# Attention pooling in four column strips, products six steps ahead, biases as weight rows, and a new schedule of steps

### Which function is being tuned?

```python
e = jnp.stack([tbl_0[ids[:, 0]], ..., tbl_49[ids[:, 49]]], axis=1)      # (1024, 50, 300)

def _attn_pool(x, mask, w_a, b_a, w_b):
    score = jnp.exp((x @ w_a + b_a) @ w_b)
    score = jnp.where(mask == 0, PAD, score)
    p = jax.nn.softmax(score, axis=1)                                   # over the 50 features
    return jnp.einsum('bne,bn->be', x, p[..., 0])

mask = jnp.sign(jnp.sum(jnp.abs(x), axis=2))[..., None]
q1 = _attn_pool(x, mask, w1, b1, w2)
q2 = _attn_pool(x, mask, w3, b3, w4)
h = jnp.concatenate([q1, q2], axis=1) @ w5 + b5                         # (1024, 300)
f6 = h @ w6 + b6
iu, ju = jnp.triu_indices(E, k=1)
cross = h[:, iu] * h[:, ju] * (v @ v.T)[iu, ju]                         # (1024, 44850)
f7 = cross @ w7 + b7
out8 = jnp.concatenate([f6, f7], axis=1) @ w8 + b8
z = jnp.einsum('bu,bku->bk', out8, label_embedding)                     # 200 keys of 300
# then a small tower: [z, dense_ctx] @ W_top1, relu, @ W_top2, relu, @ W_top3
```

### Which lines change?

- Row tiles: one row tile of a half still holds two features of 64 samples, the other 24 hold eight features of 16 samples. Those 24 are pooled in six rounds of four matmuls with 32 weight columns, each in its own column strip of the array and its own 32 partitions of PSUM. `pm` shrinks from 3200 to 896 columns per partition; a maximum over features now takes in eight groups of partitions, so `maxima` grows from 6 to 16 dependent steps, and the subtraction of the maximum moves from ScalarE's bias to VectorE.
- Schedule: `JOIN`, `BESIDE`, `FROM` and `GAP` are new. The attention lies beside 290 steps (206 before), the program has 1009 steps (934), split steps begin at 286 (200).
- The spread and product of a step run six steps ahead of its sum (four before), with seven buffers of high and low parts (five) and five of key rows (six). VectorE makes all low parts of w7 until the first tile has ended, and each fourth after.
- The biases b5, b6, b8 are a further row of w5, w6, w8 against a row of ones, in place of a matmul of their own.

```diff
-XB = 5
-NXB = XT // XB
 XW = EMB + 1
+PARTS, PSAM = 4, 16
+ROUNDS = 6
+BLOCK = [0, 5, 9, 13, 17, 21, 25]
+NXB = len(BLOCK) - 1
...
-JOIN = [0, 82, 181, 216, 378, 445, 545, 579]
+JOIN = [0, 124, 200, 290, 364, 488, 564, 654]
 END = [j + KT for j in JOIN]
 NSTEP = max(END)
-FROM = 200
-LA = 4
-NF, NH = 6, 5
+FROM = 286
+LA = 6
+NF, NH = 6, 7
 NS = 4
...
-GAP = 8
+GAP = 9
 ZK = 5
 ZT = KEYS // ZK
-ZR = 6
+ZR = 5
 Z_RATE = {4: 2.8, 3: 2.8, 2: 1.9, 1: 0.9, 0: 5.0}
 TAIL, TOP, JOINS = 7, 4, 4
 H_UNITS = 3
-ATT_STEPS = 6
+ATT_STEPS = 16
 ROWS_FIRST = 22
-BESIDE = {**{n_: 20 for n_ in range(2, 6)}, **{n_: 11 for n_ in range(6, 16)}, 16: 8, 17: 8}
+BESIDE = {2: 34, 3: 34, 4: 34, 5: 28, **{n_: 18 for n_ in range(6, 10)}, **{n_: 12 for n_ in range(10, 16)}, 16: 8, 17: 8}
 BEGIN = {n_: sum(BESIDE[a] for a in range(2, n_)) for n_ in range(2, 19)}
...
 def on_pool(r):
-    return r % 4 != 3
+    return PAIR_BEGIN[SPLIT_PAIRS[r]] > END[0] and r % 4 != 3
 def low_counts(r):
-    return r + 1 - (r + 1) // 4, (r + 1) // 4
+    n = sum(on_pool(a) for a in range(r + 1))
+    return n, r + 1 - n
...
-        w8 = sb("w8", [CH, 6, EMB])
-        qT = sb("qT", [CH, 3, 2, P])
-        hT = qT[:, :, 0, :]
-        featT = qT[:, :, 1, :]
+        w8 = sb("w8", [CH + 1, 6, EMB])
+        qT = sb("qT", [CH + 1, 3, 2, P])
...
-        pm = sb("pm", [P, XT * 2 * HALF])
+        pm = sb("pm", [P, P + ROUNDS * PARTS * 2 * PSAM])
+        top += 10240
...
-                dve.wait_ge(att_step, n * ATT_STEPS + 2)
-                nc.vector.reduce_max(mx[:, :], es[:, :, :], AX.X).then_inc(att_step, 1)
-                dve.wait_ge(att_step, n * ATT_STEPS + 3)
-                nc.vector.tensor_copy(mxo[0:HALF, :], mx[HALF:P, :])
-                nc.vector.tensor_copy(mxo[HALF:P, :], mx[0:HALF, :]).then_inc(att_step, 1)
-                dve.wait_ge(att_step, n * ATT_STEPS + 4)
-                nc.vector.tensor_tensor(mxo[:, :], mx[:, :], mxo[:, :], ALU.max).then_inc(att_step, 1)
-                dve.wait_ge(att_step, n * ATT_STEPS + 5)
-                nc.vector.tensor_scalar(negmax[:, :], mxo[:, :], -1.0, None, ALU.mult).then_inc(att_step, 1)
+                dve.wait_ge(att_step, done + 2)
+                nc.vector.reduce_max(mx[:, :, :], rest, AX.X)
+                nc.vector.tensor_copy(lone[0:HALF, :], es[HALF:P, :, 0])
+                nc.vector.tensor_copy(lone[HALF:P, :], es[0:HALF, :, 0]).then_inc(att_step, 1)
+                dve.wait_ge(att_step, done + 3)
+                nc.vector.tensor_tensor(lone[:, :], lone[:, :], es[:, :, 0], ALU.max).then_inc(att_step, 1)
+                dve.wait_ge(att_step, done + 4)
+                lv = lone[:, :]
+                lv = bass.AP(lv.tensor, lv.offset, [lv.ap[0], [1, 2], [0, PARTS]])
+                nc.vector.copy_predicated(lone_at[:, :, :], mask[:, :, :], lv).then_inc(att_step, 1)
+                dve.wait_ge(att_step, done + 5)
+                nc.vector.tensor_tensor(mx[:, :, :], mx[:, :, :], lone_at[:, :, :], ALU.max).then_inc(att_step, 1)
+                dve.wait_ge(att_step, done + 6)
+                nc.vector.tensor_copy(mxo[0:HALF, :, :], mx[HALF:P, :, :])
+                nc.vector.tensor_copy(mxo[HALF:P, :, :], mx[0:HALF, :, :]).then_inc(att_step, 1)
+                dve.wait_ge(att_step, done + 7)
+                nc.vector.tensor_tensor(mx[:, :, :], mx[:, :, :], mxo[:, :, :], ALU.max).then_inc(att_step, 1)
+                dve.wait_ge(att_step, done + 8)
+                for a in range(4):
+                    b = a ^ 1
+                    last = nc.vector.tensor_copy(mxo[32 * a:32 * (a + 1), :, :], mx[32 * b:32 * (b + 1), :, :])
+                last.then_inc(att_step, 1)
+                dve.wait_ge(att_step, done + 9)
+                nc.vector.tensor_tensor(mx[:, :, :], mx[:, :, :], mxo[:, :, :], ALU.max).then_inc(att_step, 1)
+                dve.wait_ge(att_step, done + 10)
+                nc.vector.stream_shuffle(mxo[:, :, :], mx[:, :, :], [a ^ PSAM for a in range(32)]
+                                         ).then_inc(att_step, 1)
+                dve.wait_ge(att_step, done + 11)
+                nc.vector.tensor_tensor(mx[:, :, :], mx[:, :, :], mxo[:, :, :], ALU.max).then_inc(att_step, 1)
+                dve.wait_ge(att_step, done + 12)
+                nc.vector.tensor_scalar(negmax[:, :, :], mx[:, :, :], -1.0, None, ALU.mult).then_inc(att_step, 1)
+                dve.wait_ge(att_step, done + 13)
+                nc.vector.copy_predicated(neg_at[:, :, :], mask[:, :, :], negmax[:, :, :]).then_inc(att_step, 1)
+                dve.wait_ge(att_step, done + 14)
+                nc.vector.reduce_max(neg_lone[:, :], neg_at[:, :, :], AX.X).then_inc(att_step, 1)
+                dve.wait_ge(att_step, done + 15)
+                nv = negmax[:, :, :]
+                nv = bass.AP(nv.tensor, nv.offset, [nv.ap[0], [PARTS, 2], [1, PARTS], [0, ROUNDS]])
+                nc.vector.tensor_tensor(rest, rest, nv, ALU.add)
+                nc.vector.tensor_tensor(es[:, :, 0], es[:, :, 0], neg_lone[:, :], ALU.add).then_inc(att_step, 1)
...
-            def spread(n, part):
-                lo, hi = ((0, 7), (7, 13), (13, 19), (19, XT))[part]
-                if part == 0:
-                    dve.wait_ge(ew_done, n + 1)
-                    if n > 0:
-                        dve.wait_ge(pooled, n * NXB)
-                    else:
-                        dve.wait_ge(g_step, 2)
-                pv = pm[:, :].rearrange("p (t h b) -> p t h b", t=XT, h=2)[:, lo:hi, :, :]
-                e = ew[:, :, lo:hi]
-                ev = bass.AP(e.tensor, e.offset, [e.ap[0], [1, hi - lo], [XT, 2], [0, HALF]])
-                sv = sel[:, :]
-                sv = bass.AP(sv.tensor, sv.offset, [sv.ap[0], [0, hi - lo], [0, 2], [1, HALF]])
-                nc.vector.tensor_tensor(pv, ev, sv, ALU.mult).then_inc(pm_done, 1)
+            def spread(n):
+                dve.wait_ge(ew_done, n + 1)
+                if n > 0:
+                    dve.wait_ge(pooled, n * NXB)
+                e = ew[:, :, 0:1]
+                v = sel[:, 0:HALF]
+                nc.vector.tensor_tensor(
+                    pm[:, 0:P].rearrange("p (j h b) -> p j h b", j=PARTS, h=2),
+                    bass.AP(e.tensor, e.offset, [e.ap[0], [0, PARTS], [XT, 2], [0, PSAM]]),
+                    bass.AP(v.tensor, v.offset, [v.ap[0], [PSAM, PARTS], [0, 2], [1, PSAM]]),
+                    ALU.mult).then_inc(pm_done, 1)
+                e = ew[:, :, 1:2]
+                v = sel[:, HALF:HALF + PSAM]
+                nc.vector.tensor_tensor(
+                    pm[:, P:].rearrange("p (t h b) -> p t h b", h=2, b=PSAM),
+                    bass.AP(e.tensor, e.offset, [e.ap[0], [1, XT - 1], [XT, 2], [0, PSAM]]),
+                    bass.AP(v.tensor, v.offset, [v.ap[0], [0, XT - 1], [0, 2], [1, PSAM]]),
+                    ALU.mult).then_inc(pm_done, 1)
...
             def exp_weights(n):
                 act.wait_ge(att_step, (n + 1) * ATT_STEPS)
                 if n > 0:
-                    act.wait_ge(pm_done, n * 4)
-                for head in range(2):
-                    last = nc.scalar.activation(ew[:, head, :], es[:, head, :], ACT.Exp,
-                                                bias=negmax[:, head:head + 1])
-                last.then_inc(ew_done, 1)
+                    act.wait_ge(pm_done, n * 2)
+                nc.scalar.activation(ew[:, :, :], es[:, :, :], ACT.Exp).then_inc(ew_done, 1)
...
                 if j < 2:
-                    last = nc.scalar.activation(
-                        qT[:, :, :, j * HALF:(j + 1) * HALF],
-                        ps[0:CH, MISC, 0:3 * P].rearrange("p (c h b) -> p c h b", c=3, h=2), ACT.Copy)
+                    if j == 0:
+                        act.wait_ge(init_done, 7)
+                    for head in range(2):
+                        last = nc.scalar.activation(
+                            qT[0:CH, :, head, j * HALF:(j + 1) * HALF].rearrange("p c (j b) -> p c j b", b=PSAM),
+                            ps[0:CH, MISC, 0:3 * P].rearrange("p (c j h b) -> p h c j b", c=3, h=2, b=PSAM)[:, head],
+                            ACT.Copy)
...
-            def pool_rows(n, ts):
-                pmv = pm[:, :].rearrange("p (t m) -> p t m", t=XT)
-                for t in ts:
-                    if t == 0:
-                        pe.wait_ge(pm_done, n * 4 + 4)
+            def pool_rows(n, rounds):
+                parts = pm[:, P:].rearrange("p (t m) -> p t m", m=2 * PSAM)
+                for f in rounds:
+                    if f == 0:
+                        pe.wait_ge(pm_done, n * 2 + 2)
                         if n > 0:
                             pe.wait_ge(q_done, n)
-                    last = nc.tensor.matmul(ps[:, POOLED, 0:XW], pmv[:, t, :], x[:, n % 2, t, :],
-                                            start=(t == 0), stop=(t == XT - 1))
-                    if t % XB == XB - 1:
-                        last.then_inc(pooled, 1)
```

(156 more changed lines are left out.)

### What does the profiler show before the change?

The page is one execution under the profiler, slowest core; times in us unless marked ns, Lnnn a source line. Parts: engine busy times, 40 slices in busy tenths (PEclk is TensorE's granted clock), DMA queues, the critical chain, the costliest instruction groups (busy, mean ns, idle before and its releaser), DMA issues.

```text
span 2299.8 us, 33491 instructions
## 1 busy us (share of the span) xinstructions
PE 1930.1 (84%) x10311; PEld 1607.4 (70%) x10311; DVE 1633.2 (71%) x6023; ACT 810.9 (35%) x1919; POOL 1279.9 (56%) x1066
## 2 busy tenths in 40 slices
PE   1688999988999999999999999999999999994021
PEld 0456666666778888888888898888888877763011
DVE  5488888888523344478868847877884598786967
ACT  3244554444224444424444444344444200000000
POOL 7747677777118888818858867687888300000000
PEclk9789999999999999999999999999999999997555
DMA  6446555555225222267747736875772399797976
GB/s 195 136 143 205 166 164 162 157 159 162 58 65 174 71 75 76 71 223 270 268 150 270 266 115 223 281 253 184 271 274 89 119 340 335 287 351 256 396 272 257
DMA packets 135990, 459.29 MB, mean 200 GB/s; under 512 B 20931, under 2 KB 21227, under 8 KB 135684
## 3 DMA queue, kind: packets, MB, share of 16 engines
q1 hardware_dynamic: 116612, 395.70, 50.4%
q0 software_dynamic: 19200, 61.47, 9.5%
HBM read 457.08 MB, written 0.00 MB: 199 GB/s over the span
## 4 chain that ended last, share of the span: by engine, by line
PE 46%; issue 19%; POOL 16%; DVE 13%; ACT 4%; DMA 3%; SPq 0%; DVEq 0%; POOLq 0%; ACTq 0%
PE ps L1084 16%; PE ps L1073 9%; POOL crossL L540 7%; POOL w7L L546 6%; PE ps L927 6%; DVE junkv L568 5%; PE ps L1077 4%; PE ps L1047 4%; DVE full L639 3%; DMA w<-in_w 3%; PE ps L945 2%; POOL x L530 2%; ACT crossH L845 2%; DVE le L660 2%; PE ps L1012 2%
## 5 line engine op out<-in xcount | busy, mean ns | idle before, releaser
L540 POOL TENSOR_TENSOR crossL<-full,crossH 128x512 fp32r<-128x512 f32 x466 | 615.4, 1327 | 359.7 <-ACT crossH L845 311.9
L639 DVE SCALAR_TENSOR_TENSOR full<-ps,gate,wins 128x512 f32<-128x512 f32 (+3 forms) x803 | 490.1, 612 | 408.1 <-PE ps L1047 407.0
L660 DVE SCALAR_TENSOR_TENSOR le<-le,ps 128x300 f32<-128x300 f32 x1600 | 651.1, 458 | 32.9 <-PE ps L992 32.9
L1073 PE MATMUL ps<-w7H,crossH 128*128 128x300 f32 x1864 | 542.0, 309 | 67.9 <-POOL w7L L546 66.9
L1084 PE MATMUL ps<-w,full 128*128 128x300 f32 x1952 | 583.8, 427 | 10.8 <-DMA w<-in_w 10.5
L1073 PE MATMUL ps<-w7L,crossH 128*128 128x300 f32 x1864 | 526.3, 300 | 0.0
L530 POOL DMA_INDIRECT x<-in_table,idx x400 | 411.2, 1028 | 123.8 <-issue 114.6
L845 ACT ACTIVATE crossH<-full 128x512 fp32r<-128x512 f32 x466 | 294.8, 633 | 495.9 <-DVE full L639 426.4
L1073 PEld LDWEIGHTS ps<-w7H,crossH 128*128 128x128 f32 x1864 | 350.8, 188 | 119.1 <-POOL w7L L546 115.2
L1047 PE MATMUL ps<-hT,pick 128*128 128x512 f32 (+3 forms) x951 | 406.4, 431 | 28.6 <-DVE full L639 19.8
L1084 PEld LDWEIGHTS ps<-w,full 128*128 128x128 f32 x1952 | 351.0, 193 | 105.3 <-DMA w<-in_w 15.7
(11 more groups left out here) (82 smaller groups left out, 1133.8 us busy)
## 6 DMA issues: line engine op xcount, KB each, us to landing
le<-in_le SPq DMA_DIRECT2D x320, 750.0 KB, 5.0
w<-in_w SPq DMA_DIRECT2D x468, 300.0 KB, 4.3
x<-in_table,idx POOLq DMA_INDIRECT x400, 3.1
stage<-in_pick SPq DMA_DIRECT2D x1, 1438.0 KB, 6.1
w<-in_w SPq DMA_DIRECT2D x2, 703.1 KB
pm<-in_vi SPq DMA_DIRECT2D x1, 710.0 KB, 4.7
pm<-in_vj SPq DMA_DIRECT2D x1, 710.0 KB, 6.6
wt<-in_wt SPq DMA_DIRECT2D x1, 512.0 KB
```

Of the source, the lines that this page charges most:

```text
L540: nc.gpsimd.tensor_tensor(crossL[:, p % NH, 0:n], full[:, p % NF, 0:n], crossH[:, p % NH, 0:n].bitcast(f32), ALU.subtract).then_inc(low, 1)
L639: last = nc.vector.scalar_tensor_tensor(full[:, p % NF, cols(n, w)].rearrange("p (t b) -> p t b", b=P), ps[:, ABANK + p % 2, cols(n, w)].r ...
L660: last = nc.vector.scalar_tensor_tensor(le[:, c % ZR, k % ZK, :], le[:, c % ZR, k % ZK, :], 1.0, ps[:, OUT8, 0:EMB], ALU.mult, ALU.mult, a ...
L1073: nc.tensor.matmul(ps[:, ACC + SLOT[t], 0:EMB], crossH[:, s % NH, cols(n, 1)], w, start=False, stop=False)
```

### How fast was the old version?

| | before |
|---|---|
| median of 3 runs | 2298.73 us (2297.61 to 2299.07) |
| time of the profiled execution | 2301.55 us |
| its span in the profile | 2299.8 us |
| PE busy | 1930.1 us (84%) |
| DVE busy | 1633.2 us (71%) |
| POOL busy | 1279.9 us (56%) |
| ACT busy | 810.9 us (35%) |
| 0 to 60 us: PE, DVE, POOL busy | 8.5, 34.5, 42.7 us |
| 120 to 480 us: PE, DVE, POOL busy | 330.7, 310.5, 251.5 us |
| 700 to 900 us: PE, DVE, POOL busy | 187.2, 82.2, 174.0 us |
| 2150 to 2300 us: PE, DVE busy, granted TensorE clock | 23.7, 118.2 us, 0.50 |

### What did the forecast say?

VectorE was taken to set the pace during attention, TensorE close behind. Attention ending at 673 us, 1335 us of other steps and 213 us of keys sum to 2221, plus a little for new stalls: 2228 us, range 2180 to 2290.

### What happened to the run time?

About level: a run takes 0.43% more time than it did.

The changed kernel takes 2307.43 us (median of 4, 2305.8 to 2311.9) against 2298.17 us before: a ratio of 1.0043, interval 1.0026 to 1.0061, so a little slower. The prediction was 2228 us and faster.

The account below looks back on a forecast made before the run.

Parts of the forecast that it names:

- What the change removes from TensorE: Attention pooling on TensorE: a half's 25 matmuls become seven passes if strips run side by side; 15 us before.
- The start-up: Stage before the attention steps: no term for a change in it; the attention was to end near 673 us.
- VectorE sets the pace while the attention runs, and a half costs it the same: Attention stage: scores 24.6 us a half; `pm` falls from 3.8 to about 1 us, small instructions take 2.7 us back.
- 84 more steps beside the attention for 25 us: Attention stage: 290 steps instead of 206, so 84 more narrow products on VectorE, some 25 us.
- The deeper lookahead helps only where none run: Steps after the attention: VectorE needs about 2.25 us a step with key scores; deeper lookahead helps only without them.
- 1335 us for the other steps: Steps after the attention: 2294 tile-steps instead of 2485, fewer split steps giving 26 us back; 1335 us from about 1432.
- 213 us of keys behind the steps stay: End of the kernel, after the steps: the last two tiles' keys stay at 213 us.
- The strongest way to the other side: Attention: maxima and pooling drain both engines, some 5 us for each of 14 halves; 2320 us; chance of slower 0.10.

Follow-up runs that it names:

- split loads: Changed kernel with w5, w6 and w8 each loaded as 100 rows and then 1 row, all else as changed: 2243.56 us; other runs build on it.

### Why was the prediction wrong?

The prediction was 2228 us; measured were 2307.43 us against 2298.17 us before. The main cause is how three start-up loads are laid out. The bias became one more row of w5, w6 and w8, which made their loads 101 partitions high, and such a load ran at 17 GB/s: 24 packets of 7200 bytes in 10 us, where the same queue had moved 585 packets and 1.05 MB in those 10 us before. TensorE stood still for 52.5 us until a small load queued behind them had landed. With each load issued as 100 rows and 1 row, nothing else altered, the changed kernel took 2243.56 us, 64 us less; and with a row of zeros added to the same loads of the kernel before, that kernel took 2348.67 us, 49 us more. The Trainium skill says in "DMA: Bandwidth & Descriptors", section "Why a DMA increments its semaphore by 16 and not by 1", that a DMA uses the largest number of engines, up to 16, that divides the size of the slowest dimension on both its sides. By that rule 101, a prime, is left with one engine. The trace agrees: the queue's packets took 4.3% of the time of sixteen engines in those 10 us, less than one engine has (6.25%), and 38.1% before; with 100 rows and 1 row the wait was gone.

- **What the change removes from TensorE: right.** The prediction let the pooling matmuls run side by side. Four matmuls of 32 columns in strips of their own did: 0.09 us a record against 0.30. The Trainium skill states in "TensorEngine Tiling (Array Packing)", section "Key Properties", that different tiles can work in parallel; the trace agrees for four column strips into one PSUM bank.
- **The start-up: the step that failed.** The prediction is a sum of three stages, and the first ends with the attention, at 673 us. That took for granted a start-up as long as before, and had no term for the biases' new place in the weights. Their matmuls did go (48 records, 18.8 us of TensorE), but the term for their loads was missing. The first product came at 164.2 us against 118.6; without the 101-row loads it comes at 103.8. The stage ended at 753 us.
- **VectorE sets the pace while the attention runs, and a half costs it the same: half right.** A score still takes 0.50 us, the spread weights `pm` fell from 3.8 to 1.2 us a half, and the maxima grew from 1.4 to 4.3 us, all as forecast. But VectorE was busy for only 430 of the 534 us of that stage before, and TensorE for 493 of them. With the old schedule, a lookahead of four and split loads, the 206 steps took 494 us, with TensorE busy for 388. The prediction had no gain there. That fits TensorE's pooling having been partly on the path, but it is not shown: that kernel differs from before also in bias rows, buffer counts and the length of the start-up, and the strips alone were not tried.
- **84 more steps beside the attention for 25 us: too little, hidden by the error above.** The terms of the prediction, 535 us for 206 steps and 25 us for 84 more, give 560 us; added to the start-up they end near 680 us, though 673 was written down. At a lookahead of four with split loads the new schedule took 565 us for its 290 steps and the old one 494 us for its 206: 71 us for the 84 steps and their 191 tile-steps. So the 560 us agree with the 561 and 565 us of the kernels with spare buffers by luck: the base was some 40 us too long and the addition some 46 us too short. The changed kernel itself took 589 us, with split loads too, because its ring has no slack.
- **"The deeper lookahead helps only where none run" (no key scores): wrong in sign.** At six ahead the ring of six product buffers has no slack: VectorE can't form a product until TensorE has finished the sum six steps back, and with split loads it sat idle 205 us for that, ahead of its products. Four ahead took 2205.49 us, six ahead with eight buffers 2207.75 us, six ahead with six buffers 2243.56 us, all three with split loads.
- **1335 us for the other steps: 1367 measured.** With split loads and four ahead it is 1347 us, and with eight buffers 1355 us, so 12 to 20 of the 32 us are again the ring. The two terms that the prediction gives, 191 tile-steps fewer at 2.4 us for four and 26 us back for fewer split steps, make 1343 us out of 1432 and not 1335; the rest is the size of these estimates. In the kernel with the old schedule and four ahead, nearly the whole gain of this stage, 28 us, lies in steps 216 to 355 (268 us against 296), where VectorE takes over GpSimd's part in making the low half of w7. Whether that is the reason was not tried by itself.
- **213 us of keys behind the steps stay: 184 measured.** Before, 433 of the 1600 key scores started after the last product, the last 33 of them of the third tile from the end, and 15 us passed from its last key to the next tile's first. In the change 400 did: the next-to-last tile's first key started at 2120.3 us, with the last product at 2120.0. With the old schedule and four ahead it was 433 keys and 218 us.
- **The strongest way to the other side** was named as both engines draining at the maxima, 5 us for each of 14 halves. On TensorE that came true: between 164 and 753 us it had 14 gaps of over 3 us, 4.0 to 7.0 us long, 78 us in all, where before it had two in that stage, 6.7 us in all. The last section shows one. With spare buffers the stage still took no longer than the forecast terms (561 and 565 us against 560), but by the luck told above, and what the gaps cost was not measured.

Together: 64 us were lost to the loads and 36 to 38 us to the ring. Without these two the change takes 2205 to 2208 us, 3.9 to 4.1% faster than before, and 20 to 23 us below the prediction. With the loads alone put right it would have been 2243.56 us, inside the range of 2180 to 2290, and the errors on the lookahead and on the 84 steps would not have shown in the time.

### What carries over to other kernels?

A bias as one more weight row saves a small matmul, but look at what it does to the shape of the load: 101 rows in one transfer cost 49 to 64 us here, and with 100 rows and 1 row in two transfers no such wait was left. A lookahead counts only together with the ring behind it: with six buffers, two extra steps of distance (six in place of four) cost 38 us, and two more buffers gave 36 of them back.

### What did the runs show of the hardware?

- A load of 101 partitions by 7200 bytes ran at 17 GB/s, and single issues on SyncE while the three such loads were under way took 37.2 and 28.1 us (34.8 and 28.6 us in the kernel before with 101 rows); with 100 rows the longest issue of a weight load took 0.34 us.
- While TensorE stood still, the granted clock was 0.50 in the windows from 100 to 140 us, its lower level (1.2 GHz). In the windows view of the change, 100 to 120 us (us; busy us and count of PE, PEld, DVE, ACT, POOL; granted clock; DMA share; GB/s):

```profile
100.00:120.00 20.00, 0.00 (x0) 0.00 (x0) 0.00 (x0) 0.00 (x0) 15.14 (x18) 0.50 0.49 140
```

- A gap of 5 us was paid for twice. While VectorE works through the 16 dependent steps of the maxima, no product comes, and TensorE runs dry. Its timeline in the change around one such place:

```profile
241.01 0.72 PE L1152 MATMUL ps<-w,full 128*128 128x300 f32 x2
246.68 0.47 PE L1115 MATMUL ps<-hT,pick 128*128 128x128 f32 x1 [4.94 <-DVE full L699]
246.95 1.31 PE L1152 MATMUL ps<-w,full 128*128 128x300 f32 x2
```

and the stretches around it (columns as above):

```profile
242.00:246.00 4.00, 0.00 (x0) 0.00 (x0) 3.46 (x21) 0.00 (x0) 3.09 (x4) 1.00 0.74 227
246.00:250.00 4.00, 3.32 (x9) 2.67 (x10) 2.75 (x11) 1.58 (x6) 2.60 (x3) 0.59 0.45 125
```

The granted clock is 1.00 in the gap and 0.59 in the 4 us behind it, and the same pair of records spans 0.72 us before the gap and 1.31 us after. This comes with each half: of the 14 gaps in the attention stage five ended at 207.1, 246.7, 286.5, 333.6 and 369.2 us, where the kernel before had none over 3.0 us between 170 and 410 us, and in the 4 us behind each of the 14 the granted clock was 0.50 to 0.68. What this costs as a whole was not measured by itself.
